# Accumulators in scratch rows, scatters without a bounds check, computed end waits, and a reordered last token tile

### What does this kernel compute?

```python
x = x + xattn(layernorm(x), ctx_512, ...)            # 16 heads
h = layernorm(x)
scores = softmax(einsum('bsh,eh->bse', h, router_w) + expert_bias)
top_w, top_idx = top_k(scores, 4);  top_w /= sum(top_w)
g, u = einsum(h, gate_proj), einsum(h, up_proj)      # 16 experts, 256 -> 224
out  = einsum(silu(g) * u, down_proj)                # 224 -> 256
x = x + sum(take(out, top_idx) * top_w)
```

### What does the change do?

The adding scatters go to two scratch tensors, `even` and `odd`, with spare rows beyond the 1,024 tokens. A padding row of a tile carries the index of a spare row, so the scatters go without the bounds check that dropped such rows. At the end SyncE and ScalarE wait on a value computed from the number of tiles, in place of one branch for every possible number. SyncE reads the rows of the first tiles behind the table in two groups of four and five. The work of the last token tiles is put in another order on GpSimd, ScalarE, VectorE and TensorE; the ranks of the tile before the last use bank 1. TensorE gets six products of zeros in the last attention step, and reads its table once for each tile, not once for eight.

```diff
-NOWHERE = 8192
+NOWHERE = B * S
+ACC = 2 * B * S + P
-        odd = nc.dram_tensor("odd", (B * S, D), F32, kind="Internal").ap()
+        even, odd = (nc.dram_tensor(n, (ACC, D), F32, kind="Internal").ap() for n in ("even", "odd"))
+        def adds(used, a):
+            return (((used & (P - 1)) + (1 - a)) >> 1) * 16
...
-                sp.dma_start(out[t * P:(t + 1) * P, :], X[:, t, :]).then_inc(x1_stored, 16)
+                sp.dma_start(even[t * P:(t + 1) * P, :], X[:, t, :]).then_inc(x1_stored, 16)
...
+            row = first_rows(mybir.EngineType.SP, PH, UN // 2)
+            scattered(T)
+            for j in range(UN // 2):
+                load(PH // UN, j, row[j])
+            row = first_rows(mybir.EngineType.SP, PH + UN // 2, UN // 2 + 1)
+            for j in range(UN // 2, UN + 1):
+                load(PH // UN, j, row[j - UN // 2])
             used = tiles_used(mybir.EngineType.SP)
-            row = first_rows(mybir.EngineType.SP, PH, 1)[0]
-            scattered(T)
-            load(PH // UN, 0, row)
-            with sp.Fori(PH // UN, SURE) as q:
+            with sp.Fori(PH // UN + 1, SURE) as q:
...
-            def closed(a):
-                for n in range(UN * SURE, NT + 1):
-                    with sp.If(used == n):
-                        last = n - 1 - (n - 1 - a) % 2
-                        sp.wait_ge(added[a], nth_add(0, last))
-            closed(1)
+            sp.wait_ge(added[1], sp.to_reg(adds(used, 1)))
...
-            gp.memset(PADR[:, D + E:XR], float(NOWHERE)).then_inc(setup, 1)
+            gp.iota(PADR[:, D + E:XR], [[0, 1]], base=NOWHERE, channel_multiplier=1,
+                    allow_small_or_imprecise_dtypes=True).then_inc(setup, 1)
...
-            place(T - 2, range(0, TOPK // 2))
+            place(T - 2, range(0, TOPK - 1))
             top(T - 1)
-            place(T - 2, range(TOPK // 2, TOPK))
+            place(T - 2, range(TOPK - 1, TOPK))
...
-                gp.indirect_dma_start(out=out if j % 2 == 0 else odd,
+                gp.indirect_dma_start(out=even if j % 2 == 0 else odd,
-                                      in_=YW[:, j % UN, :], in_offset=None, bounds_check=B * S - 1, oob_is_err=False,
+                                      in_=YW[:, j % UN, :], in_offset=None,
...
+            rows_t(0, 2)                                   # ScalarE
+            index(0, 2)
+            silu(0, 1)
             xt2(T - 1)
-            for k in range(1, PH - 1):
+            act_t(0, 0)
+            for k in range(2, PH - 1):
                 steps(0, (k,))
...
-            for n in range(UN * SURE, NT + 1):
-                with act.If(used == n):
-                    act.wait_ge(added[0], nth_add(0, n - 1 - (n - 1) % 2))
+            act.wait_ge(added[0], act.to_reg(adds(used, 0)))
...
-            for k in range(3):                             # VectorE
+            for k in range(PH):
                 weight(0, k, k)
             router(T - 2)
             weights(T - 2)
+            tally(T - 2)
             residual(T - 1)
+            product(0, 0)
             norm2(T - 1)
-            tally(T - 2)
-            product(0, 0)
+            product(0, 1)
             router(T - 1)
-            product(0, 1)
+            product(0, 2)
             tally(T - 1)
             weights(T - 1)
-            weight(0, 3, 3)
-            product(0, 2)
+            product(0, 3)
             weigh(0, 0)
+            weigh(0, 1)
             tiles_of_experts()
-            weight(0, 4, 4)
-            product(0, 3)
-            weigh(0, 1)
+            product(0, 4)
             first_rows_of_tiles()
-            weight(0, 5, 5)
-            product(0, 4)
             weigh(0, 2)
-            weight(0, 6, 6)
+            tables()
             product(0, 5)
             weigh(0, 3)
-            tables()
-            weight(0, 7, 7)
...
+            def idle(n):                                   # TensorE
+                for _ in range(n):
+                    pe.matmul(bank[0][:, 0:D], ZERO[:, 0:P], ZERO[:, :], start=True, stop=True)
...
                 transposed(i, 0)
+                if i == T - 1:
+                    idle(4)
...
                 ranks(i - 2)
                 if first:
                     pe.wait_ge(n_evac, 4)
+                if i == T - 1:
+                    idle(2)
                 attend(i)
...
+            ranks(T - 2)
             fore(0)
+            fore(1)
+            route(T - 1)
+            aft(1)
+            logits(T - 1)
+            fore(2)
+            aft(2)
             pe.wait_ge(x1_done, T)
-            ranks(T - 2)
-            route(T - 1)
-            fore(1)
-            logits(T - 1)
-            aft(1)
-            fore(2)
             ranks(T - 1)
-            aft(2)
             fore(3)
...
             with pe.Fori(PH // UN, SURE) as q:
-                steps(q, range(UN))
+                for k in range(UN):
+                    steps(q, (k,))
```

More of the change, by code:

```diff
@@ L243, in chunk @@
         def chunk(acc, c):
-            return acc.rearrange("(p t) i -> p (t i)", p=P).rearrange("p (c i) -> p c i", c=CH)[:, c, :]
+            return acc[0:B * S, :].rearrange("(p t) i -> p (t i)", p=P).rearrange("p (c i) -> p c i", c=CH)[:, c, :]
         block = es.enter_context(nc.Block())
@@ L275, in _ @@
             sp.wait_ge(setup, 2)
-            sp.dma_start(odd.rearrange("(t p) i -> p t i", p=P), ZERO[:, :].unsqueeze(1).to_broadcast([P, T, D])).then_inc(zeroed, 16)
+            sp.dma_start(odd[0:B * S, :].rearrange("(t p) i -> p t i", p=P), ZERO[:, :].unsqueeze(1).to_broadcast([P, T, D])).then_inc(zeroed, 16)
             def store(t):
                 sp.wait_ge(x1_done, t + 1)
-                sp.dma_start(out[t * P:(t + 1) * P, :], X[:, t, :]).then_inc(x1_stored, 16)
+                sp.dma_start(even[t * P:(t + 1) * P, :], X[:, t, :]).then_inc(x1_stored, 16)
             def scattered(n):
@@ L626, in _ @@
                             tail(q, k)
-            for n in range(UN * SURE, NT + 1):
-                with act.If(used == n):
-                    act.wait_ge(added[0], nth_add(0, n - 1 - (n - 1) % 2))
+            act.wait_ge(added[0], act.to_reg(adds(used, 0)))
             for c in range(CH):
-                act.dma_start(SUMA[:, c, :], chunk(out, c)).then_inc(part_in[0][c], 16)
+                act.dma_start(SUMA[:, c, :], chunk(even, c)).then_inc(part_in[0][c], 16)
             for c in range(1, CH, 2):
@@ L781, in tally @@
                 dve.wait_ge(rk_done, t + 1)
-                dve.tensor_tensor(RK[:, :], bank[6][:, D + P:D + P + E], RUN[:, :], ALU.add).then_inc(rk, 1)
+                at = bank[1 if t == T - 2 else 6]
+                dve.tensor_tensor(RK[:, :], at[:, D + P:D + P + E], RUN[:, :], ALU.add).then_inc(rk, 1)
                 dve.wait_ge(rk, 2 * t + 1)
-                dve.tensor_tensor(RUN[:, :], bank[6][:, D + P + E:D + P + 2 * E], RUN[:, :], ALU.add).then_inc(rk_read, 1)
+                dve.tensor_tensor(RUN[:, :], at[:, D + P + E:D + P + 2 * E], RUN[:, :], ALU.add).then_inc(rk_read, 1)
                 dve.tensor_tensor(OR[:, :, :], OH[:, :, :], RK[:, :].unsqueeze(1).to_broadcast([P, TOPK, E]),
@@ L1132, in ranks @@
                     pe.wait_ge(rk_read, t)
-                pe.matmul(bank[6][:, D + P:D + P + E], TRI[:, :], MT[:, :], start=True, stop=True)
-                pe.matmul(bank[6][:, D + P + E:D + P + 2 * E], ONES[:, :], MT[:, :], start=True, stop=True).then_inc(rk_done, 1)
+                at = bank[1 if t == T - 2 else 6]
+                pe.matmul(at[:, D + P:D + P + E], TRI[:, :], MT[:, :], start=True, stop=True)
+                pe.matmul(at[:, D + P + E:D + P + 2 * E], ONES[:, :], MT[:, :], start=True, stop=True).then_inc(rk_done, 1)
+            def idle(n):
+                for _ in range(n):
+                    pe.matmul(bank[0][:, 0:D], ZERO[:, 0:P], ZERO[:, :], start=True, stop=True)
             def step(i, first=False):
@@ L1216, in turn_act @@
                     pe.wait_ge(at_evac, g)
+                else:
+                    pe.wait_ge(rk_read, T - 1)
                 for c in range(2):
```

### What does the profiler show before the change?

The page is one execution under the profiler, slowest core; times in us unless marked ns, Lnnn a source line. Parts: engine busy times, 40 slices in busy tenths (PEclk is TensorE's granted clock), DMA queues, the critical chain, the costliest instruction groups (busy, mean ns, idle before and its releaser), DMA issues.

```text
span 268.0 us, 6658 instructions
## 1 busy us (share of the span) xinstructions
PE 231.3 (86%) x2010; PEld 171.9 (64%) x2011; DVE 117.5 (44%) x415; ACT 127.4 (48%) x497; POOL 113.3 (42%) x101
## 2 busy tenths in 40 slices
PE   8769979999999999959799789989999999999000
PEld 6768857888888788845566456656665666666000
DVE  0453461455767658581676322323332332333004
ACT  1517276796867868692243234433443443443000
POOL 2151000011834627255287645554644655645500
PEclk9979999999999999995999999999999999999855
DMA  7999999999822113045122695544543554244477
GB/s 252 370 414 409 288 359 440 403 227 235 308 80 75 63 44 107 22 144 175 36 79 93 83 219 103 102 68 78 99 76 66 89 85 60 34 44 56 45 216 259
DMA packets 22367, 42.92 MB, mean 160 GB/s; under 512 B 3664, under 2 KB 17104, under 8 KB 21840
## 3 DMA queue, kind: packets, MB, share of 16 engines
q1 hardware_dynamic: 13456, 29.75, 35.1%
q0 software_dynamic: 7152, 8.68, 18.6%
q10 hardware_dynamic: 1728, 4.10, 4.2%
HBM read 28.33 MB, written 15.11 MB: 162 GB/s over the span
## 4 chain that ended last, share of the span: by engine, by line
PE 67%; DMA 11%; ACT 7%; DVE 6%; issue 4%; SPq 3%; POOL 1%; ACTq 1%; POOLq 0%; DVEq 0%
PE bank L1205 20%; PE bank L1229 11%; PE bank L1047 11%; ACT WORK L501 5%; DMA STAGE<-wq 5%; PE bank L1088 3%; PE bank L1065 3%; PE bank L1075 3%; PE bank L1194 3%; PE bank L1102 3%; PE bank L1218 3%; DMA out<-WORK,IDX 3%; PE bank L991 2%; DMA M<-out 2%; PE bank L1024 1%
## 5 line engine op out<-in xcount | busy, mean ns | idle before, releaser
L1205 PE MATMUL bank<-WGU,XNT 128*128 (+1 forms) x156 | 65.2, 541 | 0.0
L385 POOL DMA_INDIRECT rows<-XE,PLACE x32 | 31.8, 993 | 35.2 <-DVE PLACE L791 27.7
L415 POOL DMA_INDIRECT out<-WORK,IDX x20 | 31.2, 1560 | 28.4 <-ACT IDX L563 20.8
L1229 PE MATMUL bank<-STAGE,CA 112*128 (+1 forms) x156 | 40.0, 380 | 0.0
L501 ACT ACTIVATE WORK<-bank,NM 128x64 f32<-128x64 f32 x128 | 38.0, 349 | 3.5 <-DVE NM L680 3.4
L415 POOL DMA_INDIRECT odd<-WORK,IDX x19 | 29.5, 1555 | 19.2 <-ACT IDX L563 9.2
L1205 PEld LDWEIGHTS bank<-WGU,XNT 128*128 128x128 f32 x156 | 26.5, 190 | 14.5 <-issue 14.5
L437 ACT ACTIVATE XNT<-bank 128x256 f32<-128x256 f32 (+1 forms) x44 | 17.7, 403 | 34.3 <-PE bank L1194 34.2
L837 DVE TENSOR_TENSOR WORK<-WORK,bank 128x224 f32<-128x224 f32 x39 | 15.1, 387 | 41.4 <-ACT WORK L583 41.2
L1102 PE MATMUL bank<-N,WORK 128*128 128x256 f32 x128 | 32.8, 403 | 0.4 <-ACT WORK L437 0.4
L583 ACT ACTIVATE WORK<-bank 128x224 f32<-128x224 f32 x39 | 13.9, 357 | 37.2 <-PE bank L1205 37.2
(11 more groups left out here) (128 smaller groups left out, 298.5 us busy)
## 6 DMA issues: line engine op xcount, KB each, us to landing
WGU<-wgu SPq DMA_DIRECT2D x1, 7168.0 KB, 29.0
XNF<-rows SPq DMA_DIRECT2D x40, 136.5 KB, 2.3
STAGE<-wd SPq DMA_DIRECT2D x1, 3584.0 KB, 35.5
rows<-PADR SPq DMA_DIRECT2D x1, 2184.0 KB, 24.1
STAGE<-wq SPq DMA_DIRECT2D x4, 512.0 KB, 15.5
STAGE<-woT SPq DMA_DIRECT2D x2, 1024.0 KB, 20.5
WORK<-kcqT_a SPq DMA_DIRECT2D x2, 512.0 KB, 9.2
X<-x ACTq DMA_DIRECT2D x2, 512.0 KB, 9.2
```

The lines of the kernel that those rows point to most:

```text
L385: gp.indirect_dma_start(out=rows, out_offset=bass.IndirectOffsetOnAxis(ap=PLACE[:, t % XB, k:k + 1], axis=0), in_=XE[:, t % XB, :], in_off ...
L415: gp.indirect_dma_start(out=out if j % 2 == 0 else odd, out_offset=bass.IndirectOffsetOnAxis(ap=IDX[:, j % UN:j % UN + 1], axis=0), in_=YW ...
L1205: last = pe.matmul(bank[2 + j % 2][:, 0:2 * F], XGT[:, j % 2, c, :], WGU[:, bass.ds(e, 1), c, :].rearrange("p a f -> p (a f)"), start=(c = ...
L1229: last = pe.matmul(bank[4 + j % 2][:, 0:D], ACT_T[:, j % 2, c, :], WD[:, bass.ds(e, 1), c, :].rearrange("p a f -> p (a f)"), start=(c == 0 ...
```

### How fast was the old version?

| What | Value |
|---|---|
| Time, median of 3 runs | 271.15 us (269.78 to 271.21) |
| Profiled execution: time and span | 269.85 us and 268.0 us |
| TensorE busy | 231.3 us (86%) |
| GpSimd busy | 113.3 us (42%) |
| Placing scatter (L385), GpSimd, mean of one | 993 ns, 32 of them |
| Adding scatter (L415) into `out`, GpSimd, mean of one | 1560 ns, 20 of them |
| Share of the chain that ended last | PE 67%, DMA 11%, ACT 7%, DVE 6%, issue 4% |
| Chain, pieces of issue that open the passes of eight tiles at 179.28 and 202.74 us | 0.72 us and 0.49 us |
| Chain, VectorE's scaling (L847) ahead of the table's copy (L900) | begins at 147.86 us |
| Last adding scatter landed | 255.39 us after the start of the span |

### What happened to the run time?

New time over old: 0.9679, so faster.

The changed kernel takes 262.58 us, the median of four runs (261.15 to 263.35), against 271.18 us before (269.78 to 272.38): a ratio of 0.9679, interval 0.9611 to 0.9746. Timed again later it took 263.89 us (261.96 to 266.70) against 269.84 us, a ratio of 0.9746, interval 0.9705 to 0.9786. Medians and ranges here are of all runs, while the ratios leave out runs more than 1.5% above the fastest of the same kernel, so a ratio is not always that of the two medians beside it. The gain is 6 to 8.6 us by the medians and 2.5 to 3.2% by the ratios, and the forecast of 263.5 us lies between the two medians. The profiled execution before has a span of 268.0 us, the one after 259.3 us.

The account below looks back on a forecast made before the run. Bounds: the last token tile's routing, then TensorE at about 2.8 us an expert tile, finally two serial scatters and branches. Terms 3.5 + 0.5 + 1.2 + 2.4 + 1.1 = 8.7 us, less 1 us, gave 263.5 us, range 260.5 to 267.0.

Parts of the forecast that it names:

- The middle: Around the last token tile's routing: earlier table copy and loads, shorter TensorE waits for loads and normalisation; 3.5 us off.
- The idle products: Last attention step: products of zeros lift the clock of 0.50, but GpSimd's placing scatters swallow most; 0.5 us off.
- The reads in the loop: Expert loop on TensorE: one table read per tile removes pieces of 0.49 and 0.72 us opening a pass; 1.2 us off.
- The waits at the end: After the last scatter: one computed wait, perhaps 0.4 us, lets ScalarE's loads begin sooner than the branches did; 2.4 us off.
- The scatters without the check: Two last scatters in series: without the bounds check each costs GpSimd about 1.0 us, not 1.56; 1.1 us off.
- The discount: Middle part: TensorE, now ahead, may wait long enough for its clock to fall again; 1 us given back.
- The way to slower: Expert loop: per-tile table reads stall TensorE some 0.5 us for 24 tiles, 12 us, ending at 275.5 us; slower given 0.04.

Follow-up runs that it names:

- with the wait filled: Changed kernel with the bounds check back and six more products of zeros ahead of the last tile's route transposes: 263.20 us, ratio 0.9751.

### Why was the prediction right, and which of its terms were not?

The main cause of the gain lies in three places. The steadiest, and with 3.2 us about as large as any, is TensorE's reading of its table: read once for each tile, it left TensorE no idle time in the loop; read once for eight, it left 0.7 to 1.1 us at the start of each pass of eight tiles. With the reads by eights put back alone, the stretch from tile 8's turn to the end of the loop went from 90.17 to 93.37 us, to the hundredth what it took before; six profiled executions with one read for each tile took 90.16 or 90.17 us. The second is the end. With only the branches put back, the stretch behind the loop grew by 1.92 us. The third is the stretch up to tile 8, the first tile that needs the table: 3.3 us shorter in the first profile, 0.45 us of which came ahead of the change, and not shorter at all in the second, where the clock fell.

The forecast was 263.5 us, from a sum of 8.7 us less 1 us of discount; measured were 262.58 and, timed again, 263.89 us. The direction and most of the mechanisms were right, but that the sum equals the 8.7 us between the two profiled spans is luck. Up to tile 8 the forecast had 4.0 us (the middle and the idle products) and the first profile shows 3.28; for the loop 1.2, and it shows 3.20; for the end 3.5, and it shows 2.22.

- *The middle, 3.5 us, from an earlier table and shorter waits for the last token tile's normalisation and for the loads of two expert tiles.* The path was right, the size too large up to tile 8: 2.8 us in the first profile, without the 0.45 us ahead of the change. Of this 1.1 us lies between the table's product and tile 8 (4.92 us instead of 6.03), whose load waits no longer for the table's copy but for the last placing scatter. With the table's copy and these loads put back late alone, the copy set the start of tile 8's load again, but it took 6.39 us to tile 8, within the 4.83 to 6.70 us of nine executions with an early table; by the start of the load the worth is only known to lie between 0.1 and 1.6 us. Another 1.4 us lies between the route (TensorE's turn of the last token tile for the router) and the table: the wait of 1.67 us for the last tile's normalisation did not go away, as I had counted, it is 1.78 us, but tile 1's products now lie ahead of it. This is read from the timelines; the run with that order put back was profiled in an execution whose clock fell, and gives no price.
- *The idle products, 0.5 us, because GpSimd's placing scatters hold the weights and the residual of the last tiles.* Right as far as one execution without them shows: VectorE waited for GpSimd ahead of that residual, by 1.45 us with the idle products and 0.49 us without. They keep the granted clock at 1.00 (2.4 GHz) where it was 0.50 (1.2 GHz), and tile 0's products come earlier, but without them the wait ahead of the last tile's route is 0.82 instead of 1.78 us, and tile 8 moves by 0.4 us at most.
- *The reads in the loop, 1.2 us.* The mechanism was right, the size was not: 3.2 us. I had added two pieces of issue, 0.72 and 0.49 us. Left out were the first pass, whose wait of 1.21 us I put down to tile 9's load and counted with the middle (with the reads by eights put back alone, and the load early, tile 9 still turned 1.27 us later behind tile 8), and the first turn and products behind each read, which ran slower (in the chain 0.43 us for two transposes instead of 0.22).
- *The waits at the end, 2.4 us.* The computed wait took the 2.8 us of branches away whole, and the 0.4 us that I allowed for it did not show: ScalarE's first load began 0.02 us after the last scatter had landed. But SyncE's loads of one accumulator now fall into the last scatter into the other, which took 4.74 us instead of 3.68; with the branches back, and the padding rows still written, it was 3.79 us. So 1 us (0.7 to 2.0 us over nine executions) was given back to contention, which I had not counted.
- *The scatters without the check, 1.1 us.* Wrong; this step failed. I took GpSimd's time for an adding scatter without the check to be that of the placing scatter, 1.0 us. It is 1.56 us with and without the check, so nothing of this term came; with the check put back alone, timed beside the changed kernel, the time was 263.04 us against 263.89. The two kinds of scatter differ in more than the check: the adding one accumulates. What of that costs the 0.56 us was not tried.
- *The discount, 1 us, for a clock that falls when TensorE waits.* This does happen, and costs more where it does. Behind a wait of 1.76 to 1.78 us for the last tile's normalisation the clock held in three of seven profiled executions, of the changed kernel and its variants, and fell to 0.50 in four, the changed kernel's own second one among them; the way from the route to the table's product was then 13.96 to 15.61 us long instead of 12.29. The Trainium skill, page "TensorE: Matmul & The Clock Gate", section "What's actually happening", says that the gate's monitor is free-running and does not start with the kernel, so that the moment of a change varies. The seven traces fit that, in that the same wait sometimes ends in a fall and sometimes not; what the monitor counted no run here shows.
- *The way to slower, 24 reads that each stall TensorE by 0.5 us.* Refuted: the loop ran without a piece of issue, the time in which an engine waits for nothing that the profile shows. SyncE's read of one value took 0.55 us in the chain before and of eight 1.89 us, about 0.2 us for each more. The Trainium skill, page "Runtime: NRT & Kernel Launch", section "Instruction fetch mechanics", gives about 200 ns for each register of a TENSOR_LOAD, the instruction with which the runtime loads registers ahead of a kernel; SyncE's reads of the table here cost as much for each value.

What stays open is the spread that is left: with the wait filled the times still ran from 261.93 to 264.70 us. Open is also whether the idle products pay: without them the wait ahead of the route was 0.82 us and the clock held behind it, in the one execution profiled.

### What carries over to other kernels?

A wait that the profile puts down to a load can hide a second one, such as a table read, that ends at the same time: count both, since taking one away leaves the other. A transfer that becomes early is new traffic for whatever is still landing, so price what it collides with as well as the wait it saves. A kernel whose clock falls in some executions and holds in others should be profiled more than once before an order is judged: the same code gained 8.7 us of span in one execution and 4.5 us (268.0 to 263.5) in another.

### What did the runs show of the hardware that I had not expected?

An adding indirect scatter of 128 rows of 1 KB takes GpSimd 1.56 us, with a bounds check or without, where a plain one of 128 rows takes 1.0 us. Rows dropped by the check did not make the last scatter shorter (4.6 to 5.6 us with the check, 4.5 to 5.2 us without, each beside the loads of the other accumulator). Beside such loads the last scatter took 4.5 to 5.6 us to land, and 3.7 to 3.8 us without them. The same wait of TensorE, 1.76 to 1.78 us, was followed by a fall of the clock in four executions of seven and by none in three; the fall cost 1.7 to 3.3 us on the way to the table.
